# Summing the last element's output projection ahead of the last head group, in two attention stages

### What does this kernel compute?

```python
x = x + self_attention(layernorm(x))      # out = merge(y_ar) @ w_proj.T + b_proj + (merge(y_ma) @ w_proj.T + b_proj)
x = x + cross_attention(layernorm(x), ctx_1024, ctx_1024, mask)   # out = ctx @ Wo + bo
x = x + ffn(layernorm(x))
```

### What does the change do?

In the last element of both attentions each of the four output tiles has a bank of its own (`last_banks`), and a new function `project_last(t, *tiles)` adds the products of the named groups to tile t. Groups 0 and 1 of some tiles are added inside the last group's slot, group 2 and the rest between the last group's remaining steps, and group 3 at the end for all four tiles. In the self-attention the banks are those of `p_query`, `p_out` and `p_sum`, in the cross-attention those of `p_work` and `p_query`. VectorE adds the tiles to `res` from these banks; in the self-attention its split of the next stage's second weight (`low_next_w(1)`) now comes after these adds. The number of matmuls is the same.

```diff
@@ self_attention
+        last_banks = [p_query[:, 0, :], p_query[:, 1, :], p_out[:, :], p_sum[:, :]]
...
+                def project_last(t, *tiles):
+
+                    if tiles[0] == 0:
+                        if t < 2:
+                            pe.wait_ge(s["max_kept"], GROUPS * BATCH)
+                        else:
+                            pe.wait_ge(s["y_made"], GROUPS * BATCH)
+                    pe.wait_ge(s["zl_made"], GROUPS * (BATCH - 1) + tiles[-1] + 1)
+                    cols = slice(t * P, (t + 1) * P)
+                    mm = three_passes(last_banks[t], lambda k: zh[:, k, cols], lambda k: zl[:, k, cols],
+                                      lambda k: wh["proj"][:, k, :], lambda k: wl["proj"][:, k, :], tiles)
+                    if tiles[-1] == KT - 1:
+                        mm.then_inc(s["last_out"], 1)
...
                         q_next(3)
+                        if last and g == GROUPS - 1:
+                            project_last(0, 0, 1)
                         values(b, g, 2)
+                        if last and g == GROUPS - 1:
+                            project_last(1, 0, 1)
...
                 turn_ka(*tail, end)
+                project_last(0, 2)
+                project_last(1, 2)
                 turn_y(*tail, end)
                 near_products(*tail, (0, 1), end)
+                project_last(2, 0, 1)
                 far_products(*tail, end)
+                project_last(2, 2)
                 near_products(*tail, (2, 3), end)
+                project_last(3, 0, 1, 2)
                 for j in range(TT):
                     moving_average(*tail, j, end)
                 for t in range(TT):
-                    project_out(BATCH - 1, t)
+                    project_last(t, 3)
...
                 add_ma(*tail)
                 low_z(*tail)
+                for t in range(TT):
+                    dve.wait_ge(s["last_out"], t + 1)
+                    dve.tensor_tensor(res[:, t, :], last_banks[t], res[:, t, :], ALU.add).then_inc(s["last_added"], 1)
                 low_next_w(1)
-                for t in range(TT):
-                    add_out(BATCH - 1, t)
@@ cross_attention
+        last_banks = [p_work[:, 0, :], p_work[:, 1, :], p_query[:, 0, :], p_query[:, 1, :]]
...
                         sums(b, g, 0)
+                        if last and g == GROUPS - 1:
+                            project_last(0, 0, 1)
...
                         sums(b, g, 1)
+                        if last and g == GROUPS - 1:
+                            project_last(1, 0, 1)
...
                         sums(b, g, 2)
+                        if last and g == GROUPS - 1:
+                            project_last(2, 0, 1)
...
                 elements(pe, batch)
+                project_last(0, 2)
+                project_last(1, 2)
+                project_last(2, 2)
+                project_last(3, 0, 1, 2)
                 for t in range(TT):
-                    project_out(BATCH - 1, t, 0, 1)
+                    project_last(t, 3)
```

More of the change, by code:

```diff
@@ L137, in self_attention @@
                  "qa_made key_scores query_scores exp_made tri_made max_made max_turned max_kept pv_done recip_made "
-                 "next_w_loaded next_w_hi next_w_lo next_c_loaded y_made far_added res_loaded res_stored ma_done z_made zh_made zl_made res_ready").split()
+                 "last_out last_added next_w_loaded next_w_hi next_w_lo next_c_loaded y_made far_added res_loaded res_stored ma_done z_made zh_made zl_made res_ready").split()
         s = {n: a.sem(n) for n in names}
@@ L169, in slot_uses @@
                 return X_TURNS + ["q"]
-            if (b, g) == (BATCH, 1):
-                return OUTS
             k_ahead = (b, g) < (BATCH - 1, GROUPS - 1)
@@ L179, in self_attention @@
         USE = {}
-        for slot in [(-1, 2), (-1, 3)] + [(b, g) for b in range(BATCH) for g in range(GROUPS)] + [(BATCH, 0), (BATCH, 1)]:
+        for slot in [(-1, 2), (-1, 3)] + [(b, g) for b in range(BATCH) for g in range(GROUPS)] + [(BATCH, 0)]:
             for name in slot_uses(*slot):
@@ L281, in load_next_w, with store @@
                     sp.dma_start(rows[:, :, :], (Wq, Wk)[i].rearrange("(k p) o -> p k o", p=P)).then_inc(s["next_w_loaded"], DMA)
-                def store(b, t):
-                    taken(sp, use(b + 1, 1, OUTS[t]))
+                def store(b, t, last=False):
+                    if last:
+                        sp.wait_ge(s["last_added"], t + 1)
+                    else:
+                        taken(sp, use(b + 1, 1, OUTS[t]))
                     sp.dma_start(token_tile(x1_v, b, t), res[:, t, :]).then_inc(s["res_stored"], DMA)
@@ L316, in _ @@
                 for t in range(TT):
-                    store(BATCH - 1, t)
+                    store(BATCH - 1, t, last=True)
                 sp.wait_ge(s["res_stored"], DMA * TT * BATCH)
@@ L1060, in _ @@
                 elements(dve, batch)
+                dve.wait_ge(s["res_ready"], TT * BATCH)
                 tail, end = (BATCH - 1, GROUPS - 1), (BATCH, 0)
@@ L1139, in cross_attention @@
         p_work = a.ps("p_work", [P, 2, SEQ])
-        names = ("const_made stacks_set w_hi w_lo b_loaded bv_loaded x_loaded c_loaded m_loaded res_loaded res_stored res_ready "
+        names = ("const_made stacks_set w_hi w_lo last_out last_added b_loaded bv_loaded x_loaded c_loaded m_loaded res_loaded res_stored res_ready "
                  "m_flag m_max m_scaled m_made scale_made ln_stats ln_aggr ln_veps ln_rstd ln_done xh_made ch_made "
@@ L1197, in cross_attention @@
         USE = {}
-        for slot in [(-1, 2), (-1, 3)] + [(b, g) for b in range(BATCH) for g in range(GROUPS)] + [(BATCH, 0), (BATCH, 1), (BATCH, 2)]:
+        for slot in [(-1, 2), (-1, 3)] + [(b, g) for b in range(BATCH) for g in range(GROUPS)] + []:
             for name in slot_uses(*slot):
                 USE[slot + (name,)] = len(USE)
+        LAST_READ = [len(USE) // 2 + (len(USE) % 2 > i) for i in range(2)]
         PER_ELEMENT = USE[(2, 1, "q")] - USE[(1, 1, "q")]
@@ L1303, in load_res, with store @@
                     sp.dma_start(res[:, :, :], element(x1_v, b)).then_inc(s["res_loaded"], DMA)
-                def store(b, t):
-                    taken(sp, use_out(b, t))
+                def store(b, t, last=False):
+                    if last:
+                        sp.wait_ge(s["last_added"], t + 1)
+                    else:
+                        taken(sp, use_out(b, t))
                     sp.dma_start(token_tile(x2_v, b, t), res[:, t, :]).then_inc(s["res_stored"], DMA)
@@ L1460, in project_out, with project_last @@
                     project_rows(use_out(b, t), t, yh, yl, "wo", parts)
+                def project_last(t, *tiles):
+                    if tiles[0] == 0:
+                        if t < 2:
+                            pe.wait_ge(work_read[t], LAST_READ[t])
+                        else:
+                            pe.wait_ge(s["max_kept"], GROUPS * BATCH)
+                    pe.wait_ge(s["yl_made"], GROUPS * (BATCH - 1) + tiles[-1] + 1)
+                    cols = slice(t * P, (t + 1) * P)
+                    mm = three_passes(last_banks[t], lambda k: yh[:, k, cols], lambda k: yl[:, k, cols],
+                                      lambda k: wh["wo"][:, k, :], lambda k: wl["wo"][:, k, :], tiles)
+                    if tiles[-1] == KT - 1:
+                        mm.then_inc(s["last_out"], 1)
                 def key_scores(b, g, n):
```

### What did one profiled run look like?

The page is one execution under the profiler, slowest core; times in us unless marked ns, Lnnn a source line. Parts: engine busy times, 40 slices in busy tenths (PEclk is TensorE's granted clock), DMA queues, the critical chain, the costliest instruction groups (busy, mean ns, idle before and its releaser), DMA issues. The chain is left out here.

```text
span 2876.6 us, 43072 instructions
## 1 busy us (share of the span) xinstructions
PE 2630.7 (91%) x15344; PEld 1747.6 (61%) x15344; DVE 1846.3 (64%) x2680; ACT 1242.5 (43%) x2216; POOL 303.7 (11%) x465
## 2 busy tenths in 40 slices
PE   7999999999999998788999999999999789999999
PEld 5666666666666665544455555455554378888887
DVE  5766767667667675477878787777778353333332
ACT  4443535344444443245555555555555232222221
POOL 1111112121212021101010000100010000000000
PEclk8999999999999999799999999999999889999999
DMA  4111111111111111311212111111111130000000
GB/s 121 30 47 43 49 41 53 41 49 45 46 45 45 45 45 52 95 45 34 60 53 62 44 52 48 48 44 48 48 48 41 59 139 30 30 33 29 33 34 19
DMA packets 63254, 141.98 MB, mean 49 GB/s; under 512 B 9368, under 2 KB 10392, under 8 KB 58008
## 3 DMA queue, kind: packets, MB, share of 16 engines
q1 hardware_dynamic: 63120, 140.02, 16.3%
HBM read 72.10 MB, written 25.17 MB: 34 GB/s over the span
## 5 line engine op out<-in xcount | busy, mean ns | idle before, releaser
L1820 DVE TENSOR_REDUCE xa_negmax<-xa_p_query 128x1 f32<-128x512 f32 x512 | 343.4, 688 | 171.5 <-PE xa_p_query L1481 165.9
L1665 ACT ACTIVATE xa_prob<-xa_p_key,xa_m_scale 128x512 f32<-128x512 f32 x512 | 337.5, 686 | 189.4 <-PE xa_p_key L1467 182.6
L927 DVE TENSOR_REDUCE sa_negmax<-sa_p_query 128x1 f32<-128x384 f32 (+3 forms) x384 | 226.8, 599 | 217.0 <-PE sa_p_query L498 215.8
L1481 PE MATMUL xa_p_query<-xa_ks,xa_qs 97*128 97x512 f32 x512 | 227.3, 449 | 16.5 <-DVE xa_negmax L1820 10.1
L1467 PE MATMUL xa_p_key<-xa_qs,xa_ks 98*128 98x512 f32 x512 | 209.7, 441 | 31.4 <-ACT xa_prob L1665 28.1
L1481 PEld LDWEIGHTS xa_p_query<-xa_ks,xa_qs 97*128 97x128 f32 x512 | 96.6, 190 | 175.5 <-DVE xa_negmax L1820 128.5
L2229 DVE SCALAR_TENSOR_TENSOR ff_h<-ff_pu,ff_silu 128x512 f32<-128x512 f32 x96 | 66.4, 692 | 200.4 <-ACT ff_silu L2159 199.5
L2159 ACT ACTIVATE ff_silu<-ff_pg 128x512 f32<-128x512 f32 x96 | 57.4, 598 | 284.0 <-PE ff_pu L2111 284.0
L1467 PEld LDWEIGHTS xa_p_key<-xa_qs,xa_ks 98*128 98x128 f32 x512 | 96.7, 195 | 136.4 <-ACT xa_prob L1665 95.0
L1498 PE MATMUL xa_p_out<-xa_prob,xa_v 128*32 128x512 f32 x1024 | 141.6, 625 | 35.7 <-ACT xa_prob L1665 22.9
L490 PE MATMUL sa_p_query<-sa_ks,sa_qs 96*128 96x256 f32 (+2 forms) x512 | 167.5, 371 | 5.6 <-DMA sa_ks<-sa_ks 3.0
(11 more groups left out here) (235 smaller groups left out, 5866.5 us busy)
## 6 DMA issues: line engine op xcount, KB each, us to landing
carried_rows<-x SPq DMA_DIRECT2D x9, 1024.0 KB, 5.6
carried_rows<-in_x SPq DMA_DIRECT2D x8, 1024.0 KB, 6.5
sa_qs<-sa_qs SPq DMA_DIRECT2D x32, 256.0 KB, 2.9
sa_ks<-sa_ks SPq DMA_DIRECT2D x32, 256.0 KB, 2.9
sa_res<-in_x SPq DMA_DIRECT2D x8, 1024.0 KB, 5.4
x<-sa_res SPq DMA_DIRECT2D x32, 256.0 KB, 3.3
attention_v<-in_ctx SPq DMA_DIRECT2D x8, 1024.0 KB, 5.4
xa_qs<-xa_qs SPq DMA_DIRECT2D x32, 256.0 KB, 2.9
```

The lines of the kernel that those rows point to most:

```text
L927: dve.tensor_reduce(dst, src, AX_X, ALU.max, negate=True).then_inc(s["max_made"], 1)
L1481: pe.matmul(p_query[:, n % 2, :], qs[0:MAX_ROW, slot, h, qt * P:(qt + 1) * P], ks[0:MAX_ROW, slot, h, :], start=True, stop=True).then_inc( ...
L1665: act.activation(prob[:, n % P_RING, :], p_key[:, n % 2, :], ACT.Exp, scale=m_scale[:, 0:1]).then_inc(s["exp_made"], 1)
L1820: dve.tensor_reduce(negmax[:, h, qt:qt + 1], p_query[:, n % 2, :], AX_X, ALU.max, negate=True)\
```

### How long did it take before?

| | before |
|---|---|
| median of 3 executions | 2878.79 us (2872.44 to 2885.36) |
| profiled execution, time | 2878.34 us |
| profiled execution, span | 2876.6 us |
| PE busy | 2630.7 us (91%) |
| DVE busy | 1846.3 us (64%) |
| ACT busy | 1242.5 us (43%) |
| mean granted clock of PE | 0.971 |

### Did it help?

The edit saved 0.52% of the run time.

| | before | after |
|---|---|---|
| median, 13 executions each on one chip | 2878.9 us (2872.29 to 2889.43) | 2866.34 us (2856.14 to 2876.3) |
| ratio after / before | | 0.9948, 95% interval 0.9935 to 0.9962 |
| profiled execution, time (span) | 2878.34 us (2876.6) | 2876.3 us (2874.6) |
| PE busy | 2630.7 us (91%) | 2640.5 us (92%) |
| mean granted clock of PE | 0.971 | 0.967 |

By the ratio, the change makes the kernel faster by 0.52%, which is 15 us (11 to 19 us by the interval); the two medians differ by 12.6 us. The profiled execution of after is the longest of its 13, so its span beside that of before hides nearly all of the gain; the two ends, which the change touches, have to be read by themselves.

A forecast was written before the change was run, and what follows sets the result against it. The prediction took PE to bound both attentions' ends, where other engines wait for 48 output matmuls. Net 6 us in the self-attention and 5.7 us in the cross-attention sum to 11.7 of 2878.8 us: 2867 us, range 2858 to 2876 us.

The forecast's parts named there:

- the likeliest case: Whole kernel: the time stays within 0.5% of before, chance 0.71; faster by over 0.5% had 0.25.
- The final run shrinks by 10.1 us in the self-attention at the high clock: Self-attention's end: the run behind the last part shrinks from 12.7 us to 11 steps, 2.5 us, so 10.1 us go.
- The final run shrinks by 9.7 us in the cross-attention: Cross-attention's end: the run of output matmuls shrinks from 12.2 to 2.5 us, 9.7 us less.
- Twelve matmuls in the self-attention's last group cost 2.7 us: Self-attention's last group: PE hardly waits there, so 12 matmuls at 0.228 us push everything by 2.7 us.
- Eighteen in the cross-attention's last group cost 3 us, a quarter hidden by waits: Cross-attention's last group: 18 matmuls take 4.1 us, waits for the exponentials hide a quarter, so 3 us.
- Six matmuls in the self-attention's wait for y are free: Self-attention's tail: six matmuls go into the 6.29 us wait for y at no cost.
- Eighteen between the self-attention's remaining steps cost 3 us, and the clock returns 3 us: Self-attention's tail: about half of 18 matmuls' 4 to 8 us shows, 3 us; the high clock's sooner return gives back 3.
- Eighteen in the cross-attention's wait for the last part are free: Cross-attention's tail: 18 matmuls (4.1 us) fit the 5.59 us wait for yl and keep the clock up.
- Bunched stores and the late weight split cost 1.5 and 1 us: Self-attention: four close stores and the weight split behind the adds cost 1.5 us; cross-attention: bunched stores cost 1 us.
- The way to a slower kernel that I named: Self-attention's tail at low clock: 30 inserted matmuls cost 13.2 us against 10.1 removed; with other losses near 2884 us.
- The other piece: Cross-attention's last group, part of the route to near 2884 us: the inserted matmuls delay its exponentials in full.

### Why was the prediction right in its result, and where its terms were off?

**The main cause.** The kernel became faster by 0.52% (15 us, 11 to 19) because each attention's last element had ended in 48 output matmuls that nothing hid, 12 to 13 us of TensorE with the other engines mostly waiting. With 36 of them done earlier, the final run (the output matmuls behind the last group's parts) up to the end of the last add fell from 13.85 to 5.33 us in the self-attention and from 13.36 to 3.76 us in the cross-attention. With the early matmuls left in place but all 48 done again at the end, the whole gain was gone (ratio 1.0008, 0.9996 to 1.002), and with the four banks alone, all 48 at the end, there was no gain clear of the noise (0.9987, 0.997 to 1.0003).

**The sum.** I forecast 2867 us, 11.7 us less, with a gain of under half a per cent as the likeliest case. Measured were a median of 2866.34 us, 12.6 us under that of before, and a ratio of 0.9948 (0.9935 to 0.9962), 15 us less. The ratio is just past half a per cent, so the likeliest case missed by a little; the interval holds both. The two ends in the profiles, each from the last group's first scores to the next stage's first transfer, are 13.9 us shorter: 8.15 us in the self-attention, forecast 6, and 5.73 us in the cross-attention, forecast 5.7. That second agreement is luck, two misses that cancel, and in the first four misses cancel in part. Term by term:

- *The final run shrinks by 10.1 us in the self-attention at the high clock.* It shrank by 8.5 us. The step that failed is the assumption of the high clock: the 2.17 us wait for the last part is still in front of it, and the first matmuls of the 12 again started 0.43 us apart (granted clock 0.51 from the start of the run over its first 3.14 us), so 11 steps took 4.2 us, not 2.5.
- *The final run shrinks by 9.7 us in the cross-attention.* 9.6 us; here the early matmuls filled the wait in front and the run was at 2.4 GHz throughout (1.00).
- *Twelve matmuls in the self-attention's last group cost 2.7 us.* 2.05 us, and with these matmuls alone moved to behind the last group's slot (the part of the program that makes its scores and sums), the stretch fell back by 1.9 us.
- *Eighteen in the cross-attention's last group cost 3 us, a quarter hidden by waits.* 3.8 us of the 4.1 that they take; against the variant that moves them behind the slot it is 4.3 us: nothing was hidden. The waits of that slot are on ScalarE's exponentials, and while PE works on the early matmuls ScalarE has no scores either. Its idle time before three exponentials in a row grew from 1.65 to 3.00 us, so the wait wasn't filled but came again behind.
- *Six matmuls in the self-attention's wait for y are free.* They were: from the start of the reciprocal to the first matmul behind y it took 4.14 us before and 4.15 us after.
- *Eighteen between the self-attention's remaining steps cost 3 us, and the clock returns 3 us.* Mis-sized on the good side: the stretch from the reciprocal to the final run got 2.1 us shorter. From the reciprocal's end on its granted clock went from 0.50 to 0.90, and 98 matmuls took 16.5 us where 80 had taken 18.6.
- *Eighteen in the cross-attention's wait for the last part are free.* They were: 5.52 us from the reciprocal to the final run before, 5.53 us after.
- *Bunched stores and the late weight split cost 1.5 and 1 us.* 0.45 and 0.04 us. From the end of the last add to the next stage it was 2.5 us before and 2.9 and 2.5 us after; four stores issued within 2.3 to 3.3 us landed nearly as soon after the last add as one every 2.7 us did. The late weight split cost nothing: it ended 0.72 us before the next stage began, and with the banks and the late split but no matmul put ahead this piece took 2.50 us, against 2.47 before.

**The other side.** The way to a slower kernel that I named (low clock in the self-attention's tail, every early matmul at 0.44 us) happened only in part: the six matmuls in the wait for y and the next six did start 0.43 us apart, but the other 12 behind them started 0.23 us apart, and so did the 12 in the slot. The stretch from the reciprocal's end to the final run had a granted clock of 0.50 to 0.56 in the three kernels without early matmuls in it (before, the four banks alone, the change in the cross-attention alone), and of 0.90 in the three that have them where the change puts them. The other piece, that the insertions delay the cross-attention's exponentials in full, is what was measured.

How many matmuls run slow behind a wait was not the same in all kernels: the cross-attention's final run of 48 matmuls behind a wait of 5.6 to 5.7 us began with 6 slow ones in the kernel before and with 14 in the variant that changed only the banks. The Trainium skill, "TensorE: Matmul & The Clock Gate", Part 1, says that the engine is slow by default, that activity releases it, and that the number of slow matmuls at the start of a kernel differs from run to run of it. These two traces agree with it, behind a wait instead of at the kernel's start.

**What stays open.** With the self-attention changed alone the time fell by 13.6 us (9 to 18) where the ends give 8.6, and with the slot's matmuls moved behind the slot it fell by 24 us (18 to 30) where the ends give 16.4. The variant that changed only the banks has nearly the same excess, 3.8 us less time (9 less to 1 more) with ends 1.0 us longer, though it puts no matmul ahead; all three are compared with the same 25 executions of before. These alone ran from 2874.24 us at a mean granted clock of 0.974 to 2891.51 us at 0.965. The long stretch between the ends, whose instructions are the same in all kernels, took 1064.7 to 1076.1 us in seven profiles, with no visible relation to the change. So scatter of the clock is the likelier reason for the excess; whether a small part of it follows the first end is not shown.

### What carries over to other kernels?

When a stage ends in a sum over parts, open the accumulators early and leave only the last part's share behind the last result; count what is left by the bare matmul steps, at the clock that such a run has behind the same wait in the trace of before (here 0.43 us a step instead of 0.23). Put the early share into waits on a result that doesn't need PE (here the reciprocal and the split of y), up to what the wait holds, not into slots where PE feeds the engine that it then waits for: there 18 matmuls of 4.1 us cost 3.8. Compare such a change by the stretches it touches, bounded by the same instructions in both traces; the spans of the two profiled executions differed by 2.0 us where the ends differed by 13.9.

### What did the runs show of the hardware that I had not expected?

More matmuls in a stretch can make it shorter: in the self-attention's tail it took 22.08 us from the start of the reciprocal to the final run with 80 matmuls behind the reciprocal's end, and 19.95 us with 98; the granted clock from the reciprocal's end on was 0.50 and 0.90.

The clock can fall while the engine is busy. In the variant that moves the early matmuls of the last group's slot to right behind it, the self-attention's final run of 12 began at 2.4 GHz after a wait of 2.17 us, and after four matmuls went down to 1.2 GHz for the rest. Timeline of PE there, and two windows (length, busy time and count of PE, PEld, DVE, ACT and POOL, granted clock, DMA share, GB/s):

```profile
1171.06 0.50 PE L435 MATMUL sa_p_query<-sa_w_proj_hi,sa_zh 128*128 128x512 f32 x1 [2.17 <-DVE sa_zl L987]
1171.40 0.39 PE L436 MATMUL sa_p_query<-sa_w_proj_lo,sa_zh 128*128 128x512 f32 x1
1171.63 0.40 PE L437 MATMUL sa_p_query<-sa_w_proj_hi,sa_zl 128*128 128x512 f32 x1
1171.86 0.39 PE L435 MATMUL sa_p_query<-sa_w_proj_hi,sa_zh 128*128 128x512 f32 x1
1172.09 0.51 PE L436 MATMUL sa_p_query<-sa_w_proj_lo,sa_zh 128*128 128x512 f32 x1
1172.40 0.63 PE L437 MATMUL sa_p_query<-sa_w_proj_hi,sa_zl 128*128 128x512 f32 x1
```

```profile
1171.06:1172.06 1.00, 1.00 (x4) 0.86 (x5) 0.00 (x0) 0.00 (x0) 0.00 (x0) 1.00 1.02 340
1172.06:1175.60 3.54, 3.53 (x9) 2.17 (x7) 2.08 (x3) 1.91 (x1) 0.00 (x0) 0.52 1.00 370
```

TensorE had been idle for 2.17 us, then busy for about a microsecond, when the clock fell. That the wait brought the fall about is likely but not shown. And the same stretch of some 1070 us between the two ends, whose instructions the change leaves as they were, moved by 11 us between the profiles of before and after with the granted clock (0.97 against 0.95), with VectorE's and ScalarE's busy times unchanged.
